# A fused four-layer kernel: SP's stores and loads of x go ahead of the first keys, the gating right behind the top two, a turn of the tail further back

## The chip, the cores and the metric

The kernel runs on one core of one Trainium2 chip. The metric is the device time of one execution in microseconds, a median of several runs. The core's engines are PE (TensorE, matrix products and transposes), DVE (VectorE), ACT (ScalarE), POOL (GpSimd) and SP (SyncE, which here only issues DMAs). Each engine works through its own instructions in order; they meet through semaphores alone.

## What is computed

x has 8 batches of 128 tokens by 512 channels. Four layers follow each other, each added to x:

```python
x = x + layer0(x)   # x W^T + 2 * mixture of 8 rank-16 adapters, gated by a softmax over the top two of 8 logits
x = x + layer1(x)   # x W^T + 0.5 * rank-32 adapter, chosen per batch
x = x + layer2(x)   # attention: 32 query heads, 8 key heads, rms norm, rope, 512 cached keys by page + 128 new, softmax, Wo
x = x + layer3(x)   # x W^T + b + 2 * rank-16 adapter, chosen per batch
```

All products are made to nearly full fp32 precision: each operand is split into a high part (rounded to fp32r) and a low part (the rest), and a product is three matmuls, high*high, high*low, low*high (matmul3, L77 to L79).

## The kernel before

The program has three stages, and every engine has its own list of instructions for each, written out by hand; there is no scheduler.

**The opening** (`beginning()` of each engine, 0 to about 125 us). Layers 0 and 1 run batch by batch in eight *slots*, k = 0 to 7. In slot k PE transposes the gated adapter output of batch k (`transpose_h`, L1694), transposes x after layer 0 of batch k-1 (`transpose_x1`, L1706), makes the router and adapter product of batch k+1 (`route`), its base product (`times_w0`), layer 1 of batch k-1 (`times_a1`, `times_w1`, `times_b1`) and the transpose of x after layer 1 of batch k-2 (`transpose_y`, L1737). DVE (`slot_step`) picks the top two logits of batch k+1 in `choose(k+1)` (L1287 to L1294), makes the gate in `gate(k+1)` (L1301 to L1313, the last of which releases `transpose_h(k+1)`), and the low parts `low_low(k-1)` (L1333) and `low_yT(k-2)` (L1342). ACT (`slot`) makes the high parts (`high_low`, L967, `high_yT`, L975) and two small pieces of the gate (`gate_weights`, L951, `second_weight`, L955).

The transposed x after layer 1 is wanted again in each of the 64 attention steps, so SP stores its two parts to DRAM (`store_x(k)`, L440, `x_parts`) and loads them back per step (`load_x`, L371, into X). For batches 1 to 5 the parts share one tile (KTP's second half), so ACT's `high_yT(k)` waits until the parts of batch k-1 have landed (semaphore `x_stored`).

The cached keys and values go by way of DRAM too. POOL gathers a chunk of all pages by index (`gather_chunk`, L569), SP stores it by page (`store_chunk`, L385, two DMAs), and a step loads its keys and values from there (`load_kT`, L399, `load_v`, L408). Chunks 0 to 7 must all have landed before the first keys can be loaded; from chunk 8 on there is one buffer, so gather j waits for the store of j-1. SP also loads the weights of the next head group in pieces (`load_piece`, L363), which ACT and POOL split (`w_high_part`, L823, `split_piece`, L161) in order.

**The steps** (`over_steps`). A step is one key head of one batch, 64 in all, about 16.7 us each. While PE makes the scores of step n (`score`, four heads with 128x640 results, of which a matmul makes 320 columns), it also transposes the probabilities of step n-1 (`p_transpose`, L1497), multiplies them with the values (`pv`, into MA), projects the output of step n-2 (`o_project`, into MB) and makes queries, keys and values of step n+1 (`q_project`, `kv_project`, from X). DVE takes the masked maximum of a head (L1111), ACT the exponential (L828), POOL the division by the sum (L602). The last instructions of the opening are already those of steps 0 and 1.

**The tail** (`ending()`, from about 1160 us). The scores of the last step and what remains of the last three are interleaved with layer 3: `last_transpose(k)` (L1579) turns row k, ACT and DVE split it (`last_x_high`, L890, `last_x_low`, L1198), and `last_times_a/w/b` multiply. All transposes of layer 3 use one PSUM bank (`turn_bank`), so `last_transpose(1)` waits until DVE has taken the low part of turn 0. Layer 3's products use X again.

In the text, kT(n), qT(n), kv(n), pT(n, t), v_high(n) and so on are the operations of step n on ACT or DVE, by the names of the functions.

Of the kernel before, what the change touches and what calls it, by code (L numbers as in the profile page):

```python
# [204 lines left out]
def program(nc, sem, v):  # L205
# [152 lines left out]
    with nc.Block() as block:  # L358
        @block.sync
        def _(sp):  # L360
# [94 lines left out]
            def beginning():  # L455
                load_part(0)
                load_part(2)
                sp.wait_ge(xT_in[0], 16)
                load_part(4)
                sp.dma_start(ids_i, v["ids"].partition_broadcast(P)).then_inc(ids_in, 16)  # L460
                sp.wait_ge(part_in[1], 16)
                sp.dma_start(Braw, v["bcat0"].rearrange("k (a n) -> k a n", a=REP)).then_inc(b0_in, 16)
                load_xT(2)
                load_rows(0)
                for i in range(KC + 1, 2 * KC + 1):
                    load_part(i)
                sp.wait_ge(ids_in, 16)
                for b in range(B):
                    a = sp.value_load(ids_i[0:1, b:b + 1], min_val=0, max_val=v["a1"].shape[0] - 1)
                    sp.dma_start(adapters[:, b * KC * R1:(b + 1) * KC * R1],  # L470
                                 v["a1"][bass.ds(a, 1), :, :].rearrange("a p n -> p (a n)")).then_inc(adapters_in, 16)
                for q in range(P // R1):
                    sp.dma_start(b1_raw[q * R1:(q + 1) * R1, :], v["b1"]).then_inc(b1_in, 16)
                load_rows(1)
                load_xT(3)
                load_xT(4)
                load_rows(2)
                sp.dma_start(pages_i, v["pages"]).then_inc(pages_in, 16)
                sp.dma_start(lengths_i[:, :], v["ids"][2 * B:3 * B].rearrange("(p a) -> p a", a=1)).then_inc(lens_in, 16)
                sp.dma_start(invf, v["inv_freq"].partition_broadcast(P)).then_inc(invf_in, 16)  # L480
                load_first_piece(6)
                for dst, src in ((qw, v["q_w"]), (kw, v["k_w"])):
                    sp.dma_start(dst, src.partition_broadcast(P)).then_inc(norms_in, 16)
                for i in range(6):
                    load_first_piece(i)
                load_xT(5)
                load_xT(6)
                load_rows(3)
                sp.dma_start(last_ids[:, :], v["ids"][B:2 * B].rearrange("(a n) -> a n", a=1)).then_inc(last_ids_in, 16)
                for k in range(B - 2):  # L490
                    if k == 4:
                        sp.wait_ge(mask_made, 1)
                        sp.dma_start(mask_rows, mask[0:B, 0, 0:L]).then_inc(mask_stored, 16)
                    if k == 5:
                        sp.wait_ge(first_split, NPIECE)
                        load_piece(NPIECE)
                    for s in range(2 * k - 2, 2 * k):
                        if 0 < k < 5:
                            store_chunk(Step(0, s))
                    if k == 4:  # L500
                        load_kT(Step(0, 0))
                        load_kT(Step(0, 1))
                        load_v(Step(0, 0))
                        sp.wait_ge(mask_stored, 16)
                        load_mask(Step(0, 0))
                        load_mask(Step(0, 1))
                        store_chunk(Step(0, NCH))
                    store_x(k)
                    if k == 0:
                        load_rows(4)  # L510
                    if k == 1:
                        load_xT(7)
                    if k == 3:
                        load_first_piece(7)
                    if k in (3, 4):
                        load_x(Step(0, k - 3))
                load_x(Step(0, 2))
                store_chunk(Step(0, NCH + 1))
                sp.wait_ge(w_split, 1)
                load_piece(AHEAD)  # L520
                store_chunk(Step(0, LEAD))
                store_x(B - 2)
                load_v(Step(0, 1))
                load_kT(Step(0, 2))
                sp.wait_ge(w_split, 2)
                load_piece(AHEAD + 1)
                load_x(Step(0, 3))
                store_x(B - 1)
                load_mask(Step(0, 2))
# [252 lines left out]
        def _(act):  # L782
# [117 lines left out]
            def ending():  # L900
# [5 lines left out]
                exp(now, 0)  # L906
                exp(now, 1)
                pT(last, 2)
                last_x_high(1)
                exp(now, 2)  # L910
                pT(last, 3)
                exp(now, 3)
                last_low_high_part(0)
                last_low_high_part(1)
# [67 lines left out]
            def slot(k):  # L982
# [6 lines left out]
                    high_x(k + 2)  # L989
                if k == 7:  # L990
                    q_squares(Step(0, 0))
                if k > 0:
                    high_low(k - 1)
                if k > 1:
                    high_yT(k - 2)
                if k + 1 < B:
                    second_weight(k + 1)
                if k == 3:
                    act.wait_ge(angles, 1)
                    act.activation(sinv, red, ACT.Sin).then_inc(sines, 1)  # L1000
# [59 lines left out]
        def _(dve):  # L1060
# [150 lines left out]
            def ending():  # L1211
# [11 lines left out]
                negative_max(now, 2)  # L1223
                inverse(now, 0)
                pT(last, 2)
                last_x_low(1)
                mask_max(now, 3)
                negative_max(now, 3)
                inverse(now, 1)
                pT(last, 3)  # L1230
                inverse(now, 2)
                inverse(now, 3)
                last_low_low(0)
# [110 lines left out]
            def slot_step(k):  # L1344
                low_h(k)
                if k > 0:
                    low_x1(k - 1)
                if k + 1 < B:
                    choose(k + 1)
                if k + 2 < B:  # L1350
                    low_x(k + 2)
                if k == 7:
                    q_rope_mults(Step(0, 0))
                if k > 0:
                    low_low(k - 1)
                if k > 1:
                    low_yT(k - 2)
                if k + 1 < B:
                    gate(k + 1)
                if k == 7:  # L1360
                    kT(Step(0, 0))
                add(k)
                if k > 0:
                    add1(k - 1)
                if k == 6:
                    dve.wait_ge(tabs_done, 8)
                    k_rope_mults(Step(0, 0))
                if k == 7:
                    qT(Step(0, 0))
                    k_norm(Step(0, 0))  # L1370
                    knT(Step(0, 0))
# [47 lines left out]
        def _(pe):  # L1419
# [193 lines left out]
            def ending():  # L1613
# [4 lines left out]
                last_transpose(0)  # L1618
                score(now, 1)
                p_transpose(last, 2)  # L1620
                last_transpose(1)
                score(now, 2)
                o_project(before, 0)
                p_transpose(last, 3)
                pv(last, 0)
                score(now, 3)
                last_times_a(0)
                for h in range(1, REP):
                    o_project(before, h)
                p_transpose(last, 4)  # L1630
                for t in range(1, KT):
                    pv(last, t)
# [227 lines left out]
```

## Time and profile before

| | us |
|---|---|
| median of 3 runs | 1232.7 (1227.83 to 1234.89) |
| the profiled execution | 1231.31 |
| its span, first to last instruction | 1229.7 |
| PE busy | 1209.4 (98%) |
| DVE / ACT / POOL busy | 898.9 / 748.9 / 734.7 |

Starts in the timelines count from the first instruction of the span. A timeline row gives start, duration, engine, line, operation, output<-input, partitions x elements, count, and in brackets the idle time of the engine before it and what ended that. SPq is the sequencer of SP issuing a DMA. A matmul's listed duration overlaps the next one's: the distance of two starts is what it takes of PE.

### The profile page before, as it was taken

The numbers are of one execution on the slowest core, as the hardware profiler recorded it, in microseconds if no ns is written. First come the engines' busy times: TensorE is split into PE (matmuls) and PEld (weight loads), VectorE is DVE, ScalarE is ACT, GpSimd is POOL, SyncE is SP. The second block draws the span as 40 slices with busy tenths as digits, with TensorE's granted clock in tenths as the row PEclk, the third lists the DMA queues.
The fourth block names the chain that finished last, engine by engine and source line by source line (L and its number), as shares of the span: only waits on it lengthen the run. The fifth ranks groups of instructions, "written<-read, shape, count | busy, mean of one in ns | idle before, by whom it ended". The sixth has DMA issues, their size and how long they took to land.

```text
span 1229.7 us, 28247 instructions
## 1 busy us (share of the span) xinstructions
PE 1209.4 (98%) x7132; PEld 1055.8 (86%) x7132; DVE 898.9 (73%) x2225; ACT 748.9 (61%) x2012; POOL 734.7 (60%) x904
## 2 busy tenths in 40 slices
PE   8998999999999999999999999999999999999998
PEld 6876888888888888888888888888888888888787
DVE  5574877777777777777777777777777777777743
ACT  3524666666666666666666666666667666666631
POOL 4884656666666666666666666666666666663421
PEclk9999999999999999999999999999999999999999
DMA  6678755445555545555445555455555545552101
GB/s 208 226 268 255 210 165 149 140 145 164 155 163 148 145 145 158 156 162 153 143 143 159 158 160 156 142 144 155 160 158 149 149 143 156 164 154 61 40 17 53
DMA packets 235709, 186.77 MB, mean 152 GB/s; under 512 B 142362, under 2 KB 185122, under 8 KB 235682
## 3 DMA queue, kind: packets, MB, share of 16 engines
q1 hardware_dynamic: 225026, 148.68, 41.9%
q0 software_dynamic: 10080, 36.70, 8.7%
q10 hardware_dynamic: 576, 1.05, 0.2%
q8 instruction: 14, 0.23, 0.1%
q14 instruction: 13, 0.11, 0.0%
HBM read 143.39 MB, written 43.00 MB: 152 GB/s over the span
## 4 chain that ended last, share of the span: by engine, by line
PE 89%; POOL 3%; DMA 3%; SPq 1%; DVE 1%; issue 1%; ACT 0%; ACTq 0%; POOLq 0%; DVEq 0%
PE SP L77 12%; PE SP L78 12%; PE SP L79 12%; PE PP L1497 11%; PE MB L77 7%; PE MB L79 7%; PE MB L78 7%; PE MA L77 6%; PE MA L79 6%; PE MA L78 6%; PE SP L1459 2%; POOL WL L161 1%; DMA chunk<-in_kv_chunks,chunk_rows 1%; DMA v_pages<-chunk 1%; DMA KR<-in_kv_chunks,chunk_rows 1%
## 5 line engine op out<-in xcount | busy, mean ns | idle before, releaser
L839 ACT ACTIVATE PH<-PP 128x512 fp32r<-128x512 f32 x320 | 190.3, 596 | 241.8 <-PE MA L79 175.9
L602 POOL TENSOR_SCALAR S<-S,rinv 128x640 f32<-128x640 f32 x256 | 204.5, 799 | 201.2 <-DVE rinv L1126 200.4
L1111 DVE CUSTOM_DVE_ANT_0 S<-SP,mask 128x640 f32<-128x640 f32 x256 | 209.6, 819 | 76.8 <-PE SP L79 69.1
L1130 DVE TENSOR_TENSOR PL<-PP,PH 128x512 fp32r<-128x512 f32 x320 | 218.6, 683 | 38.7 <-ACT PH L839 35.7
L828 ACT ACTIVATE S<-S,nbias,rstd 128x640 f32<-128x640 f32 x256 | 234.7, 917 | 9.1 <-DVE nbias L1120 9.0
L1497 PEld LDWEIGHTS PP<-ident,S 128*128 128x128 f32 x1280 | 155.9, 141 | 35.5 <-DVE PL L1130 0.8
L1497 PE MATMUL PP<-ident,S 128*128 128x128 f32 x1280 | 181.3, 272 | 0.6 <-DVE PL L1130 0.6
L77 PE MATMUL SP<-KTP,QTP 128*128 128x320 f32 x512 | 170.0, 332 | 1.1 <-DVE QTP L1097 0.6
L78 PE MATMUL SP<-KTP,QTP 128*128 128x320 f32 x512 | 158.4, 309 | 0.0
L79 PE MATMUL SP<-KTP,QTP 128*128 128x320 f32 x512 | 158.0, 309 | 0.0
L77 PE MATMUL MA<-PH,VH 128*128 128x512 f32 x320 | 141.7, 443 | 0.4 <-DVE PL L1130 0.3
L577 POOL TENSOR_TENSOR roped<-rt 128x64 f32<-128x64 f32 (+1 forms) x128 | 68.0, 531 | 123.7 <-DVE rt L1066 123.7
L79 PE MATMUL MA<-PH,VL 128*128 128x512 f32 x320 | 126.2, 394 | 0.0
L78 PE MATMUL MA<-PL,VH 128*128 128x512 f32 x320 | 126.0, 394 | 0.0
L77 PE MATMUL SP<-WH,X 128*128 (+1 forms) x272 | 113.4, 417 | 4.6 <-DMA X<-x_parts 4.6
L569 POOL DMA_INDIRECT chunk<-in_kv_chunks,rows x56 | 84.2, 1503 | 56.0 <-POOL rows L563 56.0
L161 POOL TENSOR_TENSOR WL<-Wraw,WH 128x640 f32 (+1 forms) x63 | 99.0, 1572 | 20.3 <-ACT WH L823 13.7
L78 PE MATMUL SP<-WL,X 128*128 (+1 forms) x272 | 108.2, 398 | 0.0
L79 PE MATMUL SP<-WH,X 128*128 (+1 forms) x272 | 108.1, 397 | 0.0
L77 PEld LDWEIGHTS SP<-KTP,QTP 128*128 128x128 f32 x512 | 96.9, 189 | 8.7 <-DVE mx L1111 1.7
L78 PEld LDWEIGHTS SP<-KTP,QTP 128*128 128x128 f32 x512 | 97.1, 190 | 5.6
L79 PE MATMUL MB<-WH,OL 128*128 (+1 forms) x256 | 101.6, 397 | 0.0
(211 smaller groups left out, 2938.4 us busy)
## 6 DMA issues: line engine op xcount, KB each, us to landing
X<-x_parts SPq DMA_DIRECT2D x64, 512.0 KB, 4.2
Wraw<-in_W SPq DMA_DIRECT2D x63, 320.0 KB, 3.3
kT_pages<-chunk SPq DMA_DIRECT2D x66, 256.0 KB, 2.5
v_pages<-chunk SPq DMA_DIRECT2D x66, 256.0 KB, 2.8
KR<-kT_pages SPq DMA_DIRECT2D x64, 256.0 KB, 4.9
VR<-v_pages SPq DMA_DIRECT2D x64, 256.0 KB, 2.9
mask<-mask_rows SPq DMA_DIRECT2D x64, 128.0 KB, 3.2
x_parts<-KTP SPq DMA_DIRECT2D x12, 256.0 KB, 3.2
```

The source lines that it names most:

```text
L77: pe.matmul(out, lhs[0], rhs[0], start=start, stop=False)
L78: pe.matmul(out, lhs[0], rhs[1], start=False, stop=False)
L79: return pe.matmul(out, lhs[1], rhs[0], start=False, stop=stop)
L161: return nc.gpsimd.tensor_tensor(lo, src, f32(hi), ALU.subtract)
L569: pool.indirect_dma_start(bounce[at], None, v["kv_chunks"], bass.IndirectOffsetOnAxis(ap=column, axis=0))\
L577: pool.tensor_tensor(o[:, :, 0:H], a[:, :, 0:H], b[:, :, H:D], ALU.subtract)
L602: pool.tensor_scalar(S[:, j.half, h, :], S[:, j.half, h, :], rinv[:, j.half, h:h + 1], 1.0, ALU.mult, ALU.mult).then_inc(probs, 1)
L828: act.activation(s, s, ACT.Exp, bias=nbias[:, j.half, h:h + 1], scale=rstd[:, j.half, h:h + 1], accum_out=rsum[:, j.half, h:h + 1]).then_i ...
L839: act.activation(P_parts(t)[0], pT_banks[t % 2], ACT.Copy).then_inc(p_high, 1)
L1111: dve.tensor_tensor_reduce(out=halves(S[:, j.half, h, :]), in0=halves(score_bank)[:, :, 0:NK // 2], in1=halves(mask[:, j.half, :]), scale=1.0,
L1130: dve.tensor_tensor(P_parts(t)[1], pT_banks[t % 2], f32(P_parts(t)[0]), ALU.subtract).then_inc(p_split, 1)
L1497: last = pe.transpose(pT_banks[t % 2][:, h * T:(h + 1) * T], S[:, j.half, h, t * P:(t + 1) * P], ident[:, :])
```

## The change

Four moves; no instruction is added or taken away.

- SP, k = 4 of the opening: `store_x(4)` and `load_x(1)` (the X of step 1) are issued before the first keys, values and masks and the store of chunk 8, instead of behind them.
- Slots, DVE: `gate(k+1)` stands ahead of `low_low(k-1)` and `low_yT(k-2)` instead of behind them; ACT: `second_weight(k+1)` ahead of `high_low(k-1)` and `high_yT(k-2)`.
- Tail, PE: `last_transpose(1)` moves from ahead of `score(now, 2)` to behind `pv(last, 0)`; `o_project(before, 1..3)` are spread around `score(now, 3)`, ahead of `last_times_a(0)`.
- Tail, ACT and DVE: `last_x_high(1)` and `last_x_low(1)` stand behind `pT(last, 3)`; DVE's `pT(last, 3)` and `inverse(now, 1)` go ahead of the masked maximum of head 3.

```diff
@@ SP @@
                         if 0 < k < 5:
                             store_chunk(Step(0, s))
-                    if k == 4:
-                        load_kT(Step(0, 0))
-                        load_kT(Step(0, 1))
-                        load_v(Step(0, 0))
-                        sp.wait_ge(mask_stored, 16)
-                        load_mask(Step(0, 0))
-                        load_mask(Step(0, 1))
-                        store_chunk(Step(0, NCH))
                     store_x(k)
...
                     if k in (3, 4):
                         load_x(Step(0, k - 3))
+                    if k == 4:
+                        load_kT(Step(0, 0))
+                        load_kT(Step(0, 1))
+                        load_v(Step(0, 0))
+                        sp.wait_ge(mask_stored, 16)
+                        load_mask(Step(0, 0))
+                        load_mask(Step(0, 1))
+                        store_chunk(Step(0, NCH))
@@ ACT, tail @@
                 pT(last, 2)
-                last_x_high(1)
                 exp(now, 2)
                 pT(last, 3)
+                last_x_high(1)
                 exp(now, 3)
@@ ACT, slot @@
+                if k + 1 < B:
+                    second_weight(k + 1)
                 if k > 0:
                     high_low(k - 1)
                 if k > 1:
                     high_yT(k - 2)
-                if k + 1 < B:
-                    second_weight(k + 1)
@@ DVE, tail @@
                 pT(last, 2)
+                pT(last, 3)
+                inverse(now, 1)
                 last_x_low(1)
                 mask_max(now, 3)
                 negative_max(now, 3)
-                inverse(now, 1)
-                pT(last, 3)
                 inverse(now, 2)
@@ DVE, slot @@
+                if k + 1 < B:
+                    gate(k + 1)
                 if k > 0:
                     low_low(k - 1)
                 if k > 1:
                     low_yT(k - 2)
-                if k + 1 < B:
-                    gate(k + 1)
@@ PE, tail @@
                 p_transpose(last, 2)
-                last_transpose(1)
                 score(now, 2)
                 o_project(before, 0)
                 p_transpose(last, 3)
                 pv(last, 0)
+                last_transpose(1)
+                o_project(before, 1)
                 score(now, 3)
+                o_project(before, 2)
+                o_project(before, 3)
                 last_times_a(0)
-                for h in range(1, REP):
-                    o_project(before, h)
                 p_transpose(last, 4)
```

## Rows read from the trace of the kernel before

**Rows 1.** The page: busy us (share of the span) and instructions.
```profile
PE 1209.4 (98%) x7132; PEld 1055.8 (86%) x7132; DVE 898.9 (73%) x2225; ACT 748.9 (61%) x2012; POOL 734.7 (60%) x904
```

**Rows 2.** Windows of 10 us: busy by engine, granted clock, DMA share, GB/s.
```profile
100.00:110.00 10.00, 5.44 (x24) 4.14 (x23) 3.96 (x8) 3.05 (x6) 1.93 (x2) 0.83 0.98 351
...
1160.00:1170.00 10.00, 7.33 (x41) 6.44 (x42) 7.13 (x14) 5.64 (x11) 5.09 (x5) 0.86 0.01 3
```

**Rows 3.** Waits of PE, 0 to 150 us: total, times, longest.
```profile
PE SP L77 <- DMA X<-x_parts: 4.6, 1, 4.6
...
PE PP L1694 <- DVE VR L1313: 2.3, 2, 1.9
```

**Rows 4.** Timelines of ACT, DVE and PE around slot 5.
```profile
60.91 0.60 ACT L975 ACTIVATE KTP<-PP 128x512 fp32r<-128x512 f32 x1 [2.62 <-DMA x_parts<-KTP]
...
65.53 0.29 DVE L1313 SCALAR_TENSOR_TENSOR VR<-SP,VR 128x128 f32<-128x128 f32 x1
...
65.88 0.33 PE L1694 MATMUL PP<-ident,VR 128*128 128x128 f32 x1 [1.93 <-DVE VR L1313]
```

**Rows 5.** Timeline of SP's queue, 79 to 121 us: start, issue time.
```profile
79.65 0.63 SPq L371 DMA_DIRECT2D X<-x_parts  x1
...
88.46 0.46 SPq L385 DMA_DIRECT2D v_pages<-KR  x1
92.74 2.10 SPq L399 DMA_DIRECT2D KR<-kT_pages  x2
...
98.31 1.36 SPq L440 DMA_DIRECT2D x_parts<-KTP  x2
99.71 0.62 SPq L371 DMA_DIRECT2D X<-x_parts  x1
...
110.72 0.34 SPq L363 DMA_DIRECT2D Wraw<-in_W  x1
...
118.98 0.46 SPq L440 DMA_DIRECT2D x_parts<-VL  x1
...
120.14 0.70 SPq L399 DMA_DIRECT2D KR<-kT_pages  x1
```

**Rows 6.** DMA issues, us to landing, issued near 79.7, 92.7, 108.5, 110.7, 118.0.
```profile
X<-x_parts SPq DMA_DIRECT2D x1, 512.0 KB, 7.4
...
KR<-kT_pages SPq DMA_DIRECT2D x2, 256.0 KB, 4.8
...
v_pages<-chunk SPq DMA_DIRECT2D x1, 256.0 KB, 4.2
...
Wraw<-in_W SPq DMA_DIRECT2D x1, 320.0 KB, 2.9
...
v_pages<-chunk SPq DMA_DIRECT2D x1, 256.0 KB, 2.4
```

**Rows 7.** Timelines of POOL, ACT and PE, 86 to 128 us.
```profile
86.99 2.68 POOL L701 TENSOR_TENSOR tabs<-rt,VR 128x512 f32<-128x512 f32 x2
...
103.65 0.60 ACT L975 ACTIVATE KTP<-PP 128x512 fp32r<-128x512 f32 x1 [6.73 <-DMA x_parts<-KTP]
...
105.11 0.50 PE L77 MATMUL SP<-WH,X 128*128 128x512 f32 x1 [4.56 <-DMA X<-x_parts]
...
108.60 0.59 PE L77 MATMUL SP<-KTP,QTP 128*128 128x320 f32 x1
...
112.99 0.96 POOL L569 DMA_INDIRECT chunk<-in_kv_chunks,chunk_rows  x1 [2.30 <-DMA v_pages<-chunk]
...
127.70 0.41 PE L77 MATMUL SP<-KTP,QTP 128*128 128x320 f32 x1 [0.20 <-DVE mx L1111]
```

**Rows 8.** Timeline of PE in the tail.
```profile
1166.85 0.86 PE L1579 MATMUL SP<-ident,resid 128*128 128x128 f32 x4 [1.87 <-DVE X L1198]
...
1169.53 0.63 PE L78 MATMUL MB<-WL,OH 128*128 128x512 f32 x1
...
1178.77 0.50 PE L77 MATMUL MA<-PH,VH 128*128 128x512 f32 x1
```

## The prediction

> **What bounds the kernel now.** I read the views in this order: busy shares, ten-microsecond windows of both ends, the waits of TensorE (PE), and then, for each of its long waits, the timelines of the engines that it waited for.
>
> PE is busy for 1209.4 of the 1229.7 us [rows 1]. Between 130 and 1150 us nearly every window shows it busy throughout, so the 64 attention steps are bound by PE's own work, which the change leaves alone. What can be won lies in the two ends: window 100 to 110 has PE busy 5.44 us, window 1160 to 1170 7.33 us, both at a reduced mean clock [rows 2]. PE's waits in the first 150 us name an X load (4.6 us, once) and the gates of L1313 (2.3 us in two waits) [rows 3]. The third long wait is in the tail (1.87 us) [rows 8].
>
> Each of the three stalls is followed by a stretch at 1.2 GHz: a 512-column matmul is then listed with 0.63 us [rows 8] and starts every 0.43 us, where at 2.4 GHz they start every 0.23 us. So a stall costs its idle time and the slow stretch behind it. Summing the starts in the timeline: idle 2.2 and slow stretch 1.7 after the gate; 4.6 and some 2.3 after the X load; 1.9 and 1.7 in the tail. That is 14.4 us, the ceiling of all this.
>
> **The change, part by part.** No instruction is added or removed; all edits move something, and none adds a wait.
>
> *1. Gate ahead of the low parts (slots 1 to 6).* In slot 4, ACT's L975 (high_yT) stood idle 2.62 us for the store of an earlier x to land and ran at 60.91; DVE's low part follows it, and only then the gate, whose last operation L1313 is at 65.53; PE started at 65.88 after 1.93 us idle, and two more waits of 0.3 [rows 4]. With the gate in front, DVE can begin it at 57.5 and ACT's second weight no longer stands behind L975; nine small operations of 0.15 to 1.4 us end by 59 to 61. PE needs it at 63.95, so the stall goes: 2.2 + 1.7 = 3.9 us by 75 us. Queued behind the gate are now ACT's and DVE's low parts for PE's times_b1. They end some 1.5 to 3 us later, which PE's position still covers by about 1 us in slots 1 and 4 (price if not: that 1 to 2 us, per slot). But what is late next? X for step 0 was issued at 79.65 and took 7.4 us [rows 5, 6]: it lands at 87.05, set by SP's wait for a gather, not by PE. PE would reach kv_project(0) at 89.25 - 3.9 = 85.3, or a little before, and stands there 1.7 to 2.2 us. The tables on POOL end at 89.67 [rows 7] and set k_rope_mults(0), behind which ACT and DVE make the low part of x1, to 92.2. So of the 3.9 us between 0.5 (if this new stall brings a slow stretch too) and 1.8 are left at 94 us. It turns out below that even these are hidden.
>
> *2. SP: store_x(4) and load_x(1) ahead of the first keys.* SP issued chunk 7 at 88.46, then waited until 92.74 for it to land before the first keys; it then issued keys, values, masks and chunk 8, and only at 98.31 store_x(4), at 99.71 load_x(1) [rows 5]. The data of the store had been ready since 85.2. Two engines hung on it: ACT's high_yT(5), idle 6.73 us until 103.65, with kT(0) and qT(0) behind it, and PE, idle 4.56 us until X landed at 105.11 [rows 7]. Now the store goes out at about 89 and X at 90: they land near 93.5 and 95.5, for the most part in the time in which SP waited anyway. Queues they move past: only SP's own. The keys' wait is on chunk 7; a megabyte now shares the DMA engines with it, so I put the keys 0 to 1 us later: issued 92.74 + 4.8 to land [rows 5, 6] is 97.5, or 98.5. From there kT(0) on ACT and DVE, two adds, qT and k_norm took 3.4 us before (104.15 to 107.56): k_norm ends at 101 to 102, PE's kn_transpose follows, and score(0,0), which was at 108.60 [rows 7], starts at 101.5 to 102.5. Earlier by 6 to 7 us there, whatever became of part 1.
>
> *3. What is late next.* SP's chain of gather, store of the chunk, next gather is not in PE's hands. Piece 9 of the weights was issued at 110.72 and took 2.9 us [rows 5, 6]: ACT would want it at about 109.5, and gets it at 113.6; behind it stand kv(1), exp(0,2) and the squares. The store of x's batch 6 was issued at 118.98 behind chunk 10 and landed 3.4 us later, at 122.4; ACT's v_high(0), at 125.32 before, waits for it. The keys of step 2, issued 120.14 [rows 5], took 4.9, as the first ones did, and stand ahead of pT(0,0). If this chain stays where it was, score(1,1), at 127.70 before [rows 7], can't be earlier than v_high(0) 122.4 to 123.1, v_low 124, the masked maximum 124.8: a gain of 2.9 us. But the chain itself should move. Chunk 9 was stored while the DMA engines were full with the late x stores and X loads, and its second half took 4.2 us; chunk 10's, with idle engines, took 2.4 [rows 6]. With SP's transfers issued by 100.4, gather and store of chunk 9 run nearly alone: 1 us less for the gather (5.6 against 4.6 for the next one) and 1.8 less for the store, so gather 10, at 112.99 [rows 7], starts at about 110.2 to 110.5, and everything behind it follows 2.6 us earlier. Then score(1,1) is earlier by 2.9 + 2.6 = 5.5 us. PE will stand some 2 to 3 us between 110 and 122 for this chain, and a slow stretch may eat up to 1.7 us. I take 4.7 us for the opening (both ends: 1.5 and 6).
>
> Here a rule of the Trainium skill speaks against it. The rows show one form of store at 4.2 and at 2.4 us. The Trainium skill, DMA: Bandwidth & Descriptors, section "Issuing engines are not separate DMA queues", says that all DMAs run on the same 16 engines and interleave: by that, an order that moves the same bytes gives nothing back unless they move into time in which the engines idle. The trace agrees that there is such time, 0.07 of the engines' share between 91 and 92 us; taken without it, the sum of this part would be 2.9, which is rival A.
>
> *4. The tail.* PE's last_transpose(1) waited 1.87 us, until 1166.85, for DVE's L1198 (1166.12 to 1166.79), and six 320-column matmuls, three of 512 and some transposes went at half clock [rows 8]. Now score(2) follows at 1165.05 (its maximum is ready then), o_project(0), p_transpose(3) and pv(0) end near 1167.8, and the transpose finds its bank free. Behind it 2 x o_project, score(3) (needs a maximum ready at 1167.6) and another two end at 1171.2. Moved behind pT(3) on ACT and DVE, the low part of x 1 is ready at about 1170.7, in time for last_times_a(0). The masked maximum of head 3 now stands behind that low part, about 1 us later than its score allows; the softmax that hangs on it is wanted at 1180, so it's covered. pv(4) was at 1178.77 [rows 8] and comes out at 1175.3: 3.4 us, of the stall's whole 3.6. Ends: 1.9 (idle time only) and 3.6. From there PE works without a long wait to the end, so it is kept.
>
> **Sum.** 4.7 + 3.4 = 8.1 us. Against the profiled execution: 1231.3 - 8.1 = 1223.2. That execution lies 1.4 us under the median of the runs shown (1232.7), against which it is 1224.6. I give 1224.
>
> **Rivals.**
> *A: the chain of chunks doesn't move.* For it: gathers and stores wait on each other, and the bytes are the same. Against: 4.2 beside 2.4 us. Opening 2.9 or, with a slow stretch, 1.5; total 5 to 6, 1226.5 to 1227.5.
> *B: the opening stall is only moved.* PE now stalls at kv_project(0), at kn_transpose(0) and for q_roped(1), each near 2 us, and each brings its slow stretch. Against: the later limits are set by SP, so slow work in front of them is hidden. Opening 0, tail 3.4: 1229.
> *C, slower: the moved megabyte delays the chain.* Place: between 88.9 and 92.7 us, where chunk 7 must land before the keys, the values, the masks and chunk 8 are issued. The chain had only 0.9 us to spare at the keys of step 2 (landed 125.04, used 125.95). Each microsecond beyond that is a microsecond of PE, and only when the delay passes 0.9 + 3.4 = 4.3 us does the whole get slower than before; with 6 us, and the slow clock behind it, 1235. An X load did once take 7.4 us beside two gathers, but here the idle time in front is 1.5 to 2 us.
> *D: the tail doesn't gain*, as ACT's exp(2) sits ahead of pT(3): 1228.
>
> **How the numbers follow.** Forecast (opening 3.5 to 6, tail 2.5 to 3.6): 0.58. A 0.20, B 0.08, D 0.06, C 0.04, all else 0.04. The likeliest case alone spans 1222 to 1227. The range takes in A, most of B and the spread of a median of few runs (the three shown are 7 us apart): 1218 to 1230. A measurement of this kernel can tell about 0.5%, 6.2 us, from no change: the forecast lies 2 us beyond it, A, B and D within. With some 2 us of spread of the medians, nine tenths of the forecast (0.52), three tenths of A (0.06) and half of all else (0.02) come out faster by over 0.5%: 0.60. Slower by as much: C and a little of the rest, 0.05. Same: 0.35.
>
> **What would show it.** Right: no wait of PE for L1313 near 64 us; ACT's L975 for row 5 before 96; score(0,0) near 102; gather 10 issued at 110 to 111; PE busy 10.00 from 1161 on apart from 0.6, pv(4) 3.4 us nearer. New: a PE wait for X near 85 us. Wrong: keys issued later than 94, or gather 10 still at 113 (A); slow clock at 87 to 92 with score(1,1) hardly moved (B); a wait of PE for L1198 that has only moved behind pv(0) (D).

## The result and the profile after

The changed kernel takes 1227.16 us (median of 20 runs, 1225.22 to 1227.67) beside 1231.15 us of the kernel before on the same chip: ratio 0.9963, 95% interval 0.9957 to 0.9969. It is faster, but by 0.37%, which is within the 0.5% that the prediction called no change. The forecast was 1224, the range 1218 to 1230. One of the 20 executions of the kernel before took 3092.51 us; without it its median would be 1231.03. The profiled execution took 1227.27 us, 4.0 less than that of before, with a span of 1225.6 us; the terms of the sum are compared with it.

The page's busy line: PE has lost 2.0 us of busy time (slow stretches count as busy) and, by the difference to the span, 2.1 us of idle time.

```profile
PE 1207.4 (99%) x7132; PEld 1054.8 (86%) x7132; DVE 891.7 (73%) x2225; ACT 749.5 (61%) x2012; POOL 734.4 (60%) x904
```

Windows of after, with the columns of [rows 2]. The third line is the tail, the second the place where X was awaited. The tail has filled up, from 7.33 to 9.33 us at full clock. The opening window hasn't: PE is busy 5.08 us in it, less than before.

```profile
90.00:100.00 10.00, 8.44 (x47) 6.76 (x45) 4.43 (x9) 4.22 (x17) 5.94 (x8) 1.00 1.06 260
100.00:110.00 10.00, 5.08 (x27) 4.29 (x26) 3.55 (x9) 2.51 (x5) 2.59 (x2) 0.81 0.79 264
...
1160.00:1170.00 10.00, 9.33 (x60) 8.01 (x59) 9.03 (x20) 6.29 (x13) 6.06 (x7) 1.00 0.01 2
```

Waits of PE in the first 150 us. The long wait for X is gone, and so are those for the gate but for 0.4 us ([rows 3] had 4.6 and 2.3). In their place stands L1329, `low_x1`, the low part of x after layer 0.

```profile
PE PP L77 <- DVE QTP L1329: 5.0, 2, 3.4
...
PE MB L1467 <- DVE knew L1087: 1.9, 2, 1.5
```

The timeline of PE shows where these waits stand, and by score(0,0), score(1,1) (the first score of step 0, and the second of step 1) and, in the tail, pv(4) (the fifth product of step `last` with its values), what each end gained. Their rows, at 102.24, 127.01 and 1174.72, answer to 108.60, 127.70 and 1178.77 of [rows 7, 8].

```profile
92.20 0.33 PE L77 MATMUL PP<-QTP,PH 128*128 128x128 f32 x1 [1.56 <-DVE QTP L1329]
...
101.72 0.33 PE L1467 MATMUL MB<-ident,knew 128*128 128x128 f32 x1 [1.48 <-DVE knew L1087]
...
102.24 0.39 PE L77 MATMUL SP<-KTP,QTP 128*128 128x320 f32 x1
...
107.58 0.48 PE L77 MATMUL PP<-QTP,PH 128*128 128x128 f32 x1 [3.44 <-DVE QTP L1329]
...
127.01 0.41 PE L77 MATMUL SP<-KTP,QTP 128*128 128x320 f32 x1 [0.20 <-DVE mx L1111]
...
1167.14 0.60 PE L1579 MATMUL SP<-ident,resid 128*128 128x128 f32 x4
...
1174.72 0.50 PE L77 MATMUL MA<-PH,VH 128*128 128x512 f32 x1
```

score(0,0) starts 6.36 us earlier; at score(1,1) 0.69 are left; pv(4) is 4.05 earlier. So the opening brought 0.7 us and the tail 3.4. What swallowed the other 5.7 us is at the row of 107.58: PE had stood 3.44 us there, and then worked at half clock. The windows of single microseconds from 107 to 113 all have a granted clock of 0.50 or 0.51, and the next has 1.00:

```profile
107.00:108.00 1.00, 0.42 (x2) 0.42 (x3) 1.00 (x2) 0.00 (x0) 0.94 (x1) 0.50 0.88 336
...
112.00:113.00 1.00, 1.00 (x7) 1.00 (x6) 0.83 (x2) 0.00 (x0) 0.43 (x1) 0.51 0.80 256
113.00:114.00 1.00, 1.00 (x10) 1.00 (x10) 0.42 (x2) 0.79 (x1) 0.53 (x1) 1.00 0.12 39
```

DVE's L1329 waited for ACT's high part (L960), and ACT stood ahead of it, at L823, for a piece of the weights. It is piece 8, whose `w_high_part` ends ACT's list of slot 7 ahead of `high_x1(7)`. SP issues it behind keys, values, masks and chunk 8. The timelines of ACT and of SP (start, issue time):

```profile
98.32 0.63 ACT L804 ACTIVATE KTP<-KR 128x512 fp32r<-128x512 f32 x1 [3.06 <-DMA KR<-kT_pages]
...
105.58 0.74 ACT L823 ACTIVATE WH<-Wraw 128x640 fp32r<-128x640 f32 x1 [3.22 <-DMA Wraw<-in_W]
106.22 0.58 ACT L960 ACTIVATE QTP<-PP 128x512 fp32r<-128x512 f32 x1
```
```profile
88.91 1.06 SPq L440 DMA_DIRECT2D x_parts<-KTP  x2
90.02 0.64 SPq L371 DMA_DIRECT2D X<-x_parts  x1
91.07 3.96 SPq L399 DMA_DIRECT2D KR<-kT_pages  x2
95.14 2.66 SPq L408 DMA_DIRECT2D VR<-v_pages  x1
...
99.33 0.43 SPq L385 DMA_DIRECT2D v_pages<-chunk  x1
99.81 0.46 SPq L363 DMA_DIRECT2D Wraw<-in_W  x1
```

Piece 8 was issued at 99.81; before it was at 100.37. So it came where it always had, at about 105.5. Before, ACT came to it at 108.31 only, since PE's wait for X (to 105.11) and ACT's own wait for the store of x (to 103.65) had held up everything until then [rows 7]. That was the cover, and removing the two waits removed it.

The chain of chunks is in the timeline of POOL. Gather 10 is at 112.57, 0.4 us ahead of [rows 7], not 2.6. Gather 9 is even later than before (102.54), at 104.97: chunk 8's second half was issued at 99.33 and took 5.4 us to land; before it was issued at 97.84 and took 4.4. The two key loads were issued earlier than before (91.07) but took 3.96 us instead of 2.10 [rows 5], which left them only 0.2 us later at their end; the values behind them took 2.66 us instead of 1.35, and that made the rest of the 1.5 us.

```profile
104.97 1.06 POOL L569 DMA_INDIRECT chunk<-in_kv_chunks,chunk_rows  x1 [8.26 <-DMA v_pages<-chunk]
...
112.57 0.96 POOL L569 DMA_INDIRECT chunk<-in_kv_chunks,chunk_rows  x1 [4.64 <-DMA v_pages<-chunk]
```

### The profile page after: what moved, and what is told of

The parts are those of the page before. It is cut to its first block, busy times and chain, and to the rows that moved or that the text cites. A ratio compares the mean times of both kernels' runs of the same rounds, so it can differ in the third digit from the quotient of the medians.

```text
span 1225.6 us, 28247 instructions
## 1 busy us (share of the span) xinstructions
PE 1207.4 (99%) x7132; PEld 1054.8 (86%) x7132; DVE 891.7 (73%) x2225; ACT 749.5 (61%) x2012; POOL 734.4 (60%) x904
## 4 chain that ended last, share of the span: by engine, by line
PE 89%; DMA 3%; POOL 3%; SPq 2%; DVE 1%; issue 1%; ACT 0%; ACTq 0%; POOLq 0%; DVEq 0%
PE SP L77 12%; PE SP L78 12%; PE SP L79 12%; PE PP L1497 11%; PE MB L77 7%; PE MB L79 7%; PE MB L78 7%; PE MA L77 6%; PE MA L79 6%; PE MA L78 6%; PE SP L1459 2%; DMA chunk<-in_kv_chunks,chunk_rows 1%; POOL WL L161 1%; PE MB L1467 1%; DMA KR<-in_kv_chunks,chunk_rows 0%
```

## The experiments

All times are medians, each ratio is against the kernel before on the same chip, with its 95% interval. Between 200 and 1100 us all the kernels have PE 100% busy at full clock, so they differ at their ends only. Where an edit changes the number of lines, the line numbers in its trace differ by one from those of the text (L1312 for L1313). In a single profiled execution the opening moves by about 1 us without a cause in the code: `e3_tail_only`, whose opening is that of before, has score(1,1) at 128.89 and not 127.70. Differences of that size are read from the ratios, and the 0.7 us of the opening is one of them: beside e3 it would be 1.9, and the ratios of the change and of e3 (-0.37% and -0.22%) leave 1.8 us for it.

### One part alone

**e1_gate_only**: of the change only `gate(k+1)` and `second_weight(k+1)` ahead of the low and high parts.

```diff
@@ DVE, slot; ACT has second_weight in the same way @@
+                if k + 1 < B:
+                    gate(k + 1)
                 if k > 0:
                     low_low(k - 1)
                 if k > 1:
                     low_yT(k - 2)
-                if k + 1 < B:
-                    gate(k + 1)
```

> The kernel before with the gate edit alone (gate and second_weight ahead of the low parts in the slots). Both theories: the wait for L1313 near 64 us goes, and slot 5 starts 2 us earlier; but the X of step 1 still lands at about 105 us, and PE waits for it longer instead (8 us instead of 4.6). Total within 0.5 us of the kernel before, ratio 0.9996 to 1.0004. If the gate edit were worth what its stall costs (3.9 us), ratio 0.997.

Measured: 1231.96 us beside 1231.05, ratio 1.0005 (0.9996 to 1.0015). The gate alone is worth nothing. Its stall at 64 us is gone, but PE stands for X twice (timeline of PE), and the second wait is 3.2 us longer than before. That is 5.0 us more of waiting for X in place of the 3.9 that the gate had cost. Not all of it is the gate's doing, though: e3 below, with the gate in its old place, waits 7.50 us for X at 106.20, so the 4.56 us of before are not what the old opening always shows. What the gate is worth rests on the ratio.

```profile
86.99 0.36 PE L77 MATMUL MB<-WH,X 128*128 128x256 f32 x1 [1.86 <-DMA X<-x_parts]
...
106.10 0.79 PE L77 MATMUL SP<-WH,X 128*128 128x512 f32 x1 [7.73 <-DMA X<-x_parts]
```

**e2_sp_only**: only `store_x(4)` and `load_x(1)` ahead of the first keys.

```diff
@@ SP, k = 4; behind the keys come values, masks and chunk 8 @@
-                        load_kT(Step(0, 0))
-                        load_kT(Step(0, 1))
...
                     store_x(k)
...
                     if k in (3, 4):
                         load_x(Step(0, k - 3))
+                    if k == 4:
+                        load_kT(Step(0, 0))
+                        load_kT(Step(0, 1))
```

> The kernel before with the SP edit alone. Theory 1 (piece 8 of the weights, landed at 105.5 us in the changed kernel, holds ACT and through it the low part of x of batch 7): the opening ends as in the changed kernel, 0.7 us earlier than before, ratio 0.9994, since the gate edit is hidden behind the same wait; PE waits 3 us for L1329 near 105 us. Theory 2 (the gate edit brings part of the 0.7 us): the opening ends where it did before or later, ratio 1.000 or more.

Measured: 1229.48 us, ratio 0.9986 (0.9976 to 0.9996). The gate's stall is there (1.84 us at 65.39), and so is the new wait for L1329, with nearly the same length and place as in the whole change. It belongs to the SP part, not to the gate. Of the two theories the ratio leaves room for the first alone, whose 0.9994 is just inside the interval:

```profile
107.73 0.33 PE L77 MATMUL PP<-QTP,PH 128*128 128x128 f32 x1 [3.38 <-DVE QTP L1329]
```

**e3_tail_only**: only the tail's moves on PE, ACT and DVE.

```diff
@@ PE, tail; last_x_high(1) and last_x_low(1) follow it on ACT and DVE @@
-                last_transpose(1)
                 score(now, 2)
                 o_project(before, 0)
                 p_transpose(last, 3)
                 pv(last, 0)
+                last_transpose(1)
+                o_project(before, 1)
                 score(now, 3)
```

> The kernel before with the tail edits alone. The tail of the changed kernel was 3.3 us shorter: expected 3.3 us less in all, ratio 0.9973, the opening as before (score of step 1, head 1, near 127.7 us). If the tail gained only because the steps came in another phase, less than 2 us.

Measured: 1228.55 us, ratio 0.9978 (0.9968 to 0.9987), or 2.7 us (1.6 to 3.9). By the ratios the three parts are +0.05%, -0.14% and -0.22%, together -0.31%, and the whole is -0.37%. They add up within their intervals, and the larger share is the tail's. The opening of this run shows one thing more. PE stands 1.94 us for the gate, as before (1.93), but no slow stretch follows: the granted clock is 1.00 in window 60 to 70 and in every single microsecond from 66 to 74, where before had 0.50 from 69 to 71. PE is then earlier at the wait for X, and that wait grows to 7.50 us.

```profile
65.56 0.33 PE L1695 MATMUL PP<-ident,VR 128*128 128x128 f32 x1 [1.94 <-DVE VR L1313]
...
106.20 0.80 PE L77 MATMUL SP<-WH,X 128*128 128x512 f32 x1 [7.50 <-DMA X<-x_parts]
```

**e7_store_only**: the changed kernel, with the load of the second x back behind chunk 8; the store stays ahead.

```diff
@@ SP @@
-                    if k in (3, 4):
-                        load_x(Step(0, k - 3))
+                    if k == 3:
+                        load_x(Step(0, 0))
...
                         store_chunk(Step(0, NCH))
+                        load_x(Step(0, 1))
```

> The changed kernel with only half of the SP edit: store_x(4) ahead of the first keys, but load_x(1) behind the store of chunk 8. If the megabyte in front of the keys is what made chunk 8 late (landed 104.7 instead of 102.3), half of it makes it about 1 us less late; but PE now waits for the X of step 1 until about 105. Theory: opening as in the changed kernel within 1 us, since the X wait and the wait for piece 8 end at nearly the same time (105.1 and 105.5): ratio 0.9957 to 0.997. If the early X alone made the SP edit worth anything: 0.9975 or more, as the tail alone.

Measured: 1228.11 us, ratio 0.9967 (0.9956 to 0.9979). The wait for X is back with 7.68 us at 106.41, and gather 9 is 1.0 us earlier (103.94) than in the change, now that half of the megabyte is out of the way of chunk 8. The other runs bear this out: gather 9 starts at 102.54 before, 102.84 in e1 and 102.80 in e3, with nothing moved ahead of the keys; at 103.94 with the store alone; and at 104.97, 104.97 (e2) and 104.88 (e4) with both. For the whole e7 is the same as the change within the intervals: it matters little which of the two transfers PE waits for.

### Following the wait through the opening

**e4_split_later**: does ACT's place for piece 8 cause the 3.44 us?

```diff
@@ ACT, behind slot 7 @@
                     act.wait_ge(base_done, B)
-                    w_high_part(NPIECE, 1)
...
                 high_x1(B - 1)
+                w_high_part(NPIECE, 1)
                 exp(first, 0)
```

> The changed kernel, but ACT takes the high part of weight piece 8 behind the high part of x of batch 7 instead of ahead of it. Theory 1 (piece 8 in front of that high part took the gain of the opening): PE's wait of 3.4 us for L1329 near 104 us and the slow clock behind it go, and the opening ends 2 to 3.4 us earlier than in the changed kernel, bound then by piece 9 (issued 110.2) and the x store of batch 6 (issued 117.8); in all 1222 to 1224 where the changed kernel has 1226 to 1227, ratio to the kernel before 0.994. Theory 2 (the chain of gathers and chunk stores, 2.5 us later at chunk 8, is the limit): the wait goes, but the opening ends as in the changed kernel, ratio 0.9963.

Measured: 1226.79 us, ratio 0.9954 (0.9940 to 0.9969). PE no longer waits for L1329, and score(0,1) starts at 105.05 instead of 110.20: ACT's place for piece 8 was the cause of that wait. In all, though, the run is the same as the change within the intervals, so neither expected time came (0.994, or 0.9963 with no gain). A wait of 5.09 us opens 13 us further on, for the rope sums that POOL makes behind the split of piece 9. Piece 9 is issued at 112.35, behind chunk 9:

```profile
120.20 1.12 PE L1459 MATMUL SP<-ident,roped 128*128 128x128 f32 x4 [5.09 <-POOL roped L578]
```
```profile
115.88 0.74 ACT L823 ACTIVATE WH<-Wraw 128x640 fp32r<-128x640 f32 x1 [6.03 <-DMA Wraw<-in_W]
```

**e5_pieces_early**: as e4, with both pieces out of the chunks' way, on SP and on POOL. Piece 8 no longer stands where the change had it, at k = 5.

```diff
@@ SP @@
                         load_kT(Step(0, 1))
+                        sp.wait_ge(first_split, NPIECE)
+                        load_piece(NPIECE)
                         load_v(Step(0, 0))
...
-                store_chunk(Step(0, NCH + 1))
                 sp.wait_ge(w_split, 1)
                 load_piece(AHEAD)
+                store_chunk(Step(0, NCH + 1))
@@ POOL @@
-                gather_chunk(Step(0, NCH + 1))
                 split_piece(NPIECE, 1)
+                gather_chunk(Step(0, NCH + 1))
```

> The split-later kernel, in which PE stood 5.1 us for POOL's q sums behind piece 9 (issued at 112.4), with both pieces taken off the chain of chunks: SP issues piece 8 right behind the first keys and piece 9 ahead of the store of chunk 9, and POOL splits piece 8 ahead of gather 9. Theory 2 refined (two ties of the weight pieces to the chain of chunks, one for piece 8, one for piece 9, took the gain one after the other): piece 8 lands near 100, piece 9 near 108 to 110, the 5 us wait goes, and score(1,1), at 127.0 in the changed kernel, comes at 123 to 125, bound then by the x store of batch 6 and the keys of step 2 behind chunk 10; in all 1223 to 1225 where the changed kernel has 1227, ratio to before 0.993 to 0.995. Rival (all of it waits on gather 9 and 10 and nothing else): as the split-later kernel, 0.9954 or worse.

Measured: 1226.63 us, ratio 0.9966 (0.9954 to 0.9979). The expected 0.993 to 0.995 wasn't reached. The wait for POOL's sums shrinks to 3.82 us and has another cause: POOL itself stands 7.53 us in gather 10, which waits for the store of chunk 9, and the split and the sums stand behind it.

```profile
118.65 0.66 PE L1458 MATMUL SP<-ident,roped 128*128 128x128 f32 x4 [3.82 <-POOL roped L577]
```
```profile
114.20 0.94 POOL L568 DMA_INDIRECT chunk<-in_kv_chunks,chunk_rows  x1 [7.53 <-DMA v_pages<-chunk]
```

**e6_chunk10_last**: as e5, with chunk 10's store behind three transfers that steps 1 and 2 want.

```diff
@@ SP @@
-                store_chunk(Step(0, LEAD))
                 store_x(B - 2)
                 load_v(Step(0, 1))
                 load_kT(Step(0, 2))
+                store_chunk(Step(0, LEAD))
```

> As the kernel with early pieces, and SP issues the x store of batch 6, the values of step 1 and the keys of step 2 ahead of the store of chunk 10, so that they no longer wait for gather 10. If these transfers were the next limit: another 1 to 2.5 us, 1221 to 1223.5, ratio 0.991 to 0.993. If the limit is then elsewhere (the tables on POOL, the keys of step 0, landed at 98), as the one before within 0.5 us.

Measured: 1226.80 us, ratio 0.9961 (0.9947 to 0.9975); the wait for the sums is 3.69 us at 118.17, gather 10 at 113.71 after 7.39 us idle. No gain over e5: these transfers weren't what was late.

**e8_gather10_later**: as e6, with gather 10 out of the way of the split and the sums.

```diff
@@ POOL @@
-                gather_chunk(Step(0, LEAD))
                 split_piece(AHEAD, 2)
                 k_rope_sums(Step(0, 1))
                 q_rope_sums(Step(0, 1))
                 norms(Step(0, 1))
+                gather_chunk(Step(0, LEAD))
                 for h in range(REP):
                     normalise(Step(0, 0), h)
```

> The changed kernel with the two weight pieces and their splits moved ahead of the chunks' stores and step 2's loads ahead of chunk 10, and now also POOL's gather of chunk 10 moved behind norms(1). Theory: in the run before this one POOL stood 7.4 us in gather 10 waiting for the store of chunk 9, and split_piece(9) and the sums of the query of step 1 stood behind it, so TensorE waited 3.7 us for roped at 118.2 and worked at half clock behind. With the gather out of their way that wait goes: no TensorE wait over 1 us between 103 and 120, score(1,1) at 120 to 122 (125.3 there, 127.0 in the changed kernel), the whole 1220 to 1222.5, ratio 0.990 to 0.993. Rival: the pieces' landing or the DMA queues hold it as long anyway, the wait only has another name, ratio 0.995 to 0.997.

Measured: 1225.67 us, ratio 0.9948 (0.9935 to 0.9961). One of the six executions took 4303.85 us; without it the median would be 1225.34, and the ratio leaves it out. The ratio lies between the theory's 0.990 to 0.993 and the rival's 0.995 to 0.997; score(1,1), expected at 120 to 122, comes at 125.02. The wait for the sums is gone, and score(1,0) starts at 120.70, where after has 124.09 and before 124.79. Yet the whole is, by the medians, only some 1.5 us better than the change, and the two intervals overlap a little, so this isn't settled. The rest went in three further waits of PE. At 103.14 it stood for k_norm, ahead of all this, so the theory's "no wait over 1 us between 103 and 120" failed too. At 124.17 it stood for POOL's division by the sum, which gather 10 now delays. At 130.97 it stood for DVE.

```profile
103.14 0.33 PE L1466 MATMUL MB<-ident,knew 128*128 128x128 f32 x1 [2.70 <-DVE knew L1086]
...
124.17 1.09 PE L1496 MATMUL PP<-ident,S 128*128 128x128 f32 x8 [1.63 <-POOL S L601]
...
130.97 0.66 PE L1496 MATMUL PP<-ident,S 128*128 128x128 f32 x4 [1.41 <-DVE PL L1129]
```

**e11_gather10_last**: gather 10 once more later, behind the four divisions by the sum.

```diff
@@ POOL @@
-                gather_chunk(Step(0, LEAD))
                 for h in range(REP):
                     normalise(Step(0, 0), h)
+                gather_chunk(Step(0, LEAD))
```

> The run with gather 10 behind norms(1), with that gather moved once more, behind POOL's four normalisations of step 0. Theory: in that run the first score of step 1 came at 120.70 instead of 124.09 (the changed kernel), but POOL stood with gather 10 until 120.38 ahead of the four normalisations (3.74 us), so TensorE waited 1.63 us for S and the first product with the values came at 131.38, 0.4 us ahead of the changed kernel only. With the gather behind them the wait for S is under 0.5 us, the next gather comes at once behind it, and the product with the values comes at 129.5 to 130.5: 1 to 2 us less in all, 1223.5 to 1225, ratio 0.993 to 0.995. Rival: the later gather 10 delays chunk 10's store, and with it the following gather and piece 10; then PE waits later by as much and the time is that of the run before, 0.9945 to 0.9955.

Measured: 1228.82 us, ratio 0.9979 (0.9968 to 0.9990): 3 us worse than e8 by the medians. The rival's mechanism holds, and costs more than it said: it had put the time at e8's. The wait for S is gone and the first score of step 1 comes at 119.99, the earliest of all. But gather 10 starts at 121.10, chunk 10 is stored at 125.15, and piece 10 is issued behind it at 126.03. ACT stands 7.49 us for that piece with the exponential's and p's work behind it, and PE 4.91 us, and works at half clock behind it (0.50 from 132 to 136):

```profile
130.38 0.74 ACT L822 ACTIVATE WH<-Wraw 128x640 fp32r<-128x640 f32 x1 [7.49 <-DMA Wraw<-in_W]
```
```profile
132.38 1.11 PE L1496 MATMUL PP<-ident,S 128*128 128x128 f32 x4 [4.91 <-DVE PL L1129]
```

It is the tie of piece 8 and of piece 9 a third time: a piece of the weights behind the store of a chunk, and an engine that asks for both in order.

### Are gate and SP part worth more once the later waits are gone?

**e9_e8_old_gate**: e8, with gate and second weight in their old places.

```diff
@@ DVE, slot; ACT's second_weight likewise @@
-                if k + 1 < B:
-                    gate(k + 1)
                 if k > 0:
                     low_low(k - 1)
                 if k > 1:
                     low_yT(k - 2)
+                if k + 1 < B:
+                    gate(k + 1)
```

> The run with gather 10 behind norms(1), with the gating of slots 4 and 5 in its old place. Theory: the stalls at the gate of slots 4 and 5 (3.9 us in the kernel before) come back and, since what covered them (the waits for X and for the weight pieces) is gone, most of it stays: 2 to 4 us above the run with the new gate, ratio 0.993 to 0.996. Rival: the loads' landing covers it, as in the kernel with the gate edit alone (1.0005): within 0.5 us of the run with the new gate.

Measured: 1225.45 us, ratio 0.9946 (0.9934 to 0.9959), the same as e8. The rival holds. PE stands 1.56 us for L1313 and is slow behind it (window 60 to 70: busy 8.17 us, mean clock 0.82), whereas e8 has that window full. In return e9 lacks e8's wait of 2.46 us for X at 87.65 and has 0.2 in place of the 2.70 for k_norm. score(1,0) is at 120.78, beside 120.70:

```profile
65.15 0.33 PE L1694 MATMUL PP<-ident,VR 128*128 128x128 f32 x1 [1.56 <-DVE VR L1312]
```
```profile
87.65 0.36 PE L77 MATMUL MB<-WH,X 128*128 128x256 f32 x1 [2.46 <-DMA X<-x_parts]
```

**e10_e8_old_sp**: e8, with the store and the second x behind keys, piece 8, values, masks and chunk 8.

```diff
@@ SP, k = 4 @@
+                        load_kT(Step(0, 0))
+                        load_kT(Step(0, 1))
+                        sp.wait_ge(first_split, NPIECE)
+                        load_piece(NPIECE)
+                        load_v(Step(0, 0))
...
                     store_x(k)
...
                         load_x(Step(0, k - 3))
-                    if k == 4:
-                        load_kT(Step(0, 0))
-                        load_kT(Step(0, 1))
...
```

> The run with gather 10 behind norms(1), with the store of x's parts and the load of the second x behind keys, piece 8, values, masks and chunk 8, as before the change. Theory: the wait of TensorE for X at 105 to 106 comes back with 5 to 8 us and its slow clock: 4 to 7 us above the run with the new order, ratio 0.994 to 0.998. Rival: the order of SP's queue is worth nothing here, as the whole change's opening gained 0.7 us only: within 0.7 us of it.

Measured: 1231.79 us, ratio 1.0006 (0.9997 to 1.0015), by the medians 6.1 us more than e8. The theory holds in its 4 to 7 us over e8; its ratio (0.994 to 0.998) was reckoned from a faster e8. The wait for X is back and longer than in [rows 7], for the most part because PE comes to it 2.8 us earlier: X lands at 105.5, beside 105.1. The granted clock of window 100 to 110 is 0.50:

```profile
105.52 0.80 PE L77 MATMUL SP<-WH,X 128*128 128x512 f32 x1 [7.75 <-DMA X<-x_parts]
```

## Why the prediction was right or wrong

**Part 1, the gate: right in its outcome.** PE started `times_a1` for x1 at 92.20, as forecast (92.2), and the text said that of the 3.9 us nothing would be left in the end. e1 measures 1.0005, and e9 shows the same with other waits behind it. Two details missed. X for step 0 took 5.2 us instead of 7.4, so the new wait at kv_project(0) didn't appear in the profile of after; it did, with 1.4 to 2.5 us, in the profiles of e1, e4, e6, e7, e8 and e11. And the price of 3.9 us counted a slow stretch of 1.7 us behind the stall as if it always came; in e3 the same stall of 1.94 us had none.

**Part 2, SP, up to score(0,0): right.** X was issued at 90.02 (forecast 90), the keys were on ACT at 98.32 (97.5 to 98.5), score(0,0) came at 102.24 (101.5 to 102.5). The way there was not quite the one given: the keys went out 1.7 us earlier than before, not later, but took 7.7 us (median of the two loads) from issue to landing in place of 4.8 [rows 6].

**Part 3, what is late next: wrong, and this is the term that missed: 4.7 us forecast, 0.7 measured** (1.9 beside e3's profile, 1.8 by the ratios). Two steps failed.

First, the list of what is late next began at piece 9 of the weights. Piece 8 was left out. The trace of before had the numbers: it was issued at 100.37 and took 5.5 us, hence 105.9, and ACT's `high_x1(7)` stands behind it. With everything else 6 us earlier, ACT comes to it at 102.4. It cost PE 3.44 us and the half clock until 113. Between score(0,0) and score(1,1) the gain fell from 6.36 to 0.69 us. The forecast did allow some 2 to 3 us of standing between 110 and 122; it was longer, 3.44 us, and it came at 104, where the slow stretch fell on PE's own work.

Second, the chain of chunks was to move by 2.6 us and moved by 0.4. The price of late stores was read from chunk 9 (4.2 beside 2.4 us), and both savings came: after's gather 9 took 4.3 us in place of 5.6 to the issue of its store, and that store's second half 2.6 in place of 4.2. But the moved megabyte put the start of gather 9 off by 2.4 us: chunk 8's store was issued 1.5 us later, behind slower issues of keys and values, took 1.0 longer, and landed at 104.7, not at 102.3. The forecast had reckoned the keys' landing up to 1 us later for this megabyte, and nothing for the chunk behind them. Rival C named this place, and took it for a danger to the whole. In after it took what the faster gather and store gave. In e2 and e4, whose SP has the same order, it took more: gather 10 starts at 115.28 and 114.75, 2.3 and 1.8 us later than before. None of the profiles shows it 2.6 us earlier.

```profile
104.97 1.06 POOL L569 DMA_INDIRECT chunk<-in_kv_chunks,chunk_rows  x1 [6.86 <-DMA v_pages<-chunk]
115.28 0.96 POOL L569 DMA_INDIRECT chunk<-in_kv_chunks,chunk_rows  x1 [7.18 <-DMA v_pages<-chunk]
```

The two rows are e2's.

The Trainium skill, DMA: Bandwidth & Descriptors, "Issuing engines are not separate DMA queues", says that all DMAs run on the same 16 engines and interleave. The prediction drew from it that the same bytes in another order give nothing back except in idle time, and the trace of after agrees: gather 10 at 112.57 beside 112.99.

**The rivals.** A's mark, gather 10 still at 113, came true. Its opening of 1.5 to 2.9 us doesn't hold the 0.7 of this profile, but would hold the 1.8 of the ratios; A did not have the wait behind piece 8. That its total of 1226.5 to 1227.5 holds the measured 1227.16 is in part luck: it took its 5 to 6 us off the 1232.7 of three executions, and from the 1231.15 of twenty they give 1225.2 to 1226.2. By the opening the case is between A and B, and B's mechanism is close: a stall that is only moved, with its slow stretch. It went to other places than B had named, though: B had kn_transpose(0), which was there with 1.48 us, but not `times_a1(7)`. D didn't happen.

**Part 4, the tail: right.** 3.4 us forecast; pv(4) is 4.05 earlier, less the 0.69 that the opening brought leaves 3.36. PE has no wait for L1198 any more, `last_transpose(1)` starts at 1167.14 with no idle time before it, and the windows 1160 to 1180 have a clock of 1.00. e3 measures 2.7 us (1.6 to 3.9) for it alone.

So the sum of the profiled execution was 0.7 + 3.4 = 4.1 instead of 4.7 + 3.4 = 8.1 us, and with it the side missed too: I gave 0.60 to faster by over 0.5%, and 0.37% was measured. The range of 1218 to 1230 holds the measured time only because it was wide enough for A and most of B; the forecast of the opening had the wrong limit.

What stays open: how much the opening holds if all three ties between pieces and chunks are undone at once. e8 leaves waits of 2.46, 2.70, 1.63 and 1.41 us, and an order without the third tie (piece 10 ahead of chunk 10) was not tried.

## What to carry to other kernels

Where a long wait is removed, list everything that each engine has in front of its next product, with the time at which it lands in the trace of before, and not only what landed late: a transfer that nobody waited for, because its consumer came 3 us after it, is the next limit. In this opening, fed by one queue in order, three or four such limits lie within a few microseconds of each other, and taking the first gave about nothing: 0.7 us here for a score 6.4 us earlier, and 5.6 us, of which 3.4 in the tail, with four further reorderings. The stall of the tail, with idle queues around it, had nothing behind it, and nearly its whole price came back. And one profile is one execution: with the same code in the opening, e3 had no slow stretch where before had one, and waited 7.50 us where before waited 4.56.

## What the runs showed of the hardware beyond what was expected

The time that SP needs to issue a DMA isn't fixed. Two key loads were issued in 2.10 us before and in 3.96 us behind a megabyte of x, one of values took 2.66, where in the same trace, at 118.35, the same load took 0.49. The DMA engines were full at the slow issues (share 1.06 in window 90 to 100). The megabyte isn't the whole reason: in e1 and e3, with nothing moved ahead, the values took 3.09 and 3.03 us to issue. Whatever the reason, everything behind such an issue in SP's list is held up by it.

Waits of one length ended differently. The kernel before stands 1.93 us for the gate ahead of 65.88, and e3, with the same code in the opening, 1.94 us ahead of 65.56. Before is then slow (granted clock 0.50 from 69 to 71), and e3 isn't:

```profile
69.00:70.00 1.00, 1.00 (x4) 0.81 (x3) 0.93 (x5) 0.81 (x2) 0.91 (x1) 0.50 0.75 273
```
```profile
69.00:70.00 1.00, 1.00 (x9) 0.91 (x8) 0.60 (x1) 0.37 (x1) 0.73 (x2) 1.00 0.69 250
```

The first row is before's, the second e3's. Two waits of 1.56 us differ too. In after, the one before 92.20 left PE's clock as it was: 128-column matmuls start every 0.11 us behind it. In e9 the one before 65.15 was followed by a slow stretch, in which 512-column matmuls are listed with 0.63 us. So its length alone didn't decide it; what else did was not tried, and the slow stretch behind a short stall can't be counted on in a sum.

```profile
92.36 0.28 PE L78 MATMUL PP<-QTP,PH 128*128 128x128 f32 x1
92.47 0.28 PE L79 MATMUL PP<-QTP,PL 128*128 128x128 f32 x1
```
```profile
69.51 0.63 PE L79 MATMUL SP<-WH,KTP 128*128 128x512 f32 x1
69.94 0.63 PE L77 MATMUL SP<-WH,KTP 128*128 128x512 f32 x1
```
